# Gates of a mixture of experts spread over the partitions by DMA

### What does this kernel compute?

```python
x = hidden_states.reshape(-1, h)                      # 1024 tokens, 128 channels
scores = jax.nn.sigmoid(x @ router_weight.T)
_, top_idx = jax.lax.top_k(scores + expert_bias[None, :], 6)
top_scores = jnp.take_along_axis(scores, top_idx, axis=1)
probs = top_scores / (jnp.sum(top_scores, axis=-1, keepdims=True) + 1e-20)
...
valid = pos < CAP                                     # place of the pair in its expert
hmid = jax.nn.gelu(jnp.einsum('ech,ehf->ecf', xs, w1), approximate=True)
y = jnp.einsum('ecf,efh->ech', hmid, w2)
pair_w = jnp.where(valid, probs, 0.0)                 # the gate of a token and an expert
out = out.at[token_of].add(y_pair * pair_w)
shared = jax.nn.gelu(x @ sw1.T, approximate=True) @ sw2.T
return out + shared
```

### Which lines change?

The transposed gates are written once for a half of the tokens, in 64 partitions of a tile in SBUF, in full precision. For each gated step, two DMAs on the queue of SyncE read one expert's row (1 x 512) 64 times over and write it to 64 partitions of one of four buffers `GB`. The multiply takes its second operand from there. The matmul with `spread64`, the four ScalarE copies that build it, the doubling of the gates ahead of the transpose and the split into two parts behind it are gone.

```diff
-        GG = sb("gates_tok", [P, 4, 2 * E0])
+        GG = sb("gates_tok", [P, 4, E0])
...
-        H1, at = carve(E0 * HID0, 2, 512)
+        NG = 4
+        GB, at = carve(0, NG, 512)
+        H1, at = carve(at, 2, 512)
+        gates_rows, at = carve(at, B * T)
...
+            for i in range(2 * GATED1):
+                hf, m = divmod(i, GATED1)
+                if m == 0:
+                    sp.wait_ge(sig["gT_set"], hf + 1)
+                if i >= NG:
+                    v = i - NG
+                    sp.wait_ge(sig["hg"], v // GATED1 * STEPS1 + v % GATED1 + 1)
+                for j in range(2):
+                    row = gates_rows[2 * m + j:2 * m + j + 1, hf * HALF:(hf + 1) * HALF]
+                    sp.dma_start(GB[j * E0:(j + 1) * E0, i % NG, :],
+                                 row.unsqueeze(1).broadcast_to([1, E0, HALF])).then_inc(gates_in[i % NG], 16)
...
                         three(bank(6 + i % 2), w1, m, hThi[:, t], hTlo[:, t], True, True).then_inc(sig["mA"], 1)
-                        if m < GATED1:
-
-                            if i >= 2:
-                                pe.wait_ge(sig["hg"], i - 1)
-                            mm(bank(4 + i % 2), spread64[:, m * P:(m + 1) * P], gT[:, t], start=True, stop=True)\
-                                .then_inc(sig["mG"], 1)
...
-            def spread(k):
-
-                a = E0 // 4
-                if k == 0:
-                    act.wait_ge(load["attn"], 16)
-                copy(spread64[:].rearrange("p (e d) -> p e d", d=HID0)[:, k * a:(k + 1) * a, :],
-                     w("half64")[:, k * a:(k + 1) * a].unsqueeze(2).broadcast_to([P, a, HID0]))\
-                    .then_inc(sig["spread_set"], 1)
...
-                g = GG[:].rearrange("p j (k e) -> p j k e", k=2)
                 pos = PS[:, 2 + hf, 256:512].rearrange("p (j e) -> p j e", j=4)
-                link(stt(g[:, :, 0, :], pos, float(CAP0), wts[:], ALU.is_lt, ALU.mult))
-                cp(g[:, :, 1, :], g[:, :, 0, :]).then_inc(sig["gg_set"], 1)
+                stt(GG[:], pos, float(CAP0), wts[:], ALU.is_lt, ALU.mult).then_inc(sig["gg_set"], 1)
...
-                g = gT[:, hf * HALF:(hf + 1) * HALF]
-                link(cp(g, PS[:, GT1[hf], :]))
-                tt(g[64:128, :], PS[64:128, GT1[hf], :], g[64:128, :].bitcast(F32), ALU.subtract)\
-                    .then_inc(sig["gT_set"], 1)
+                g = gates_rows[:, hf * HALF:(hf + 1) * HALF]
+                cp(g[0:E0, :], PS[0:E0, GT1[hf], :]).then_inc(sig["gT_set"], 1)
...
                     if m < GATED1:
-                        dve.wait_ge(sig["mG"], i // STEPS1 * GATED1 + m + 1)
-                        tt(Hg[:, i % 2, :], H1[:, i % 2, :], PS[:, 4 + i % 2, :], ALU.mult).then_inc(sig["hg"], 1)
+                        n = i // STEPS1 * GATED1 + m
+                        dve.wait_ge(gates_in[n % NG], 32 * (n // NG + 1))
+                        tt(Hg[:, i % 2, :], H1[:, i % 2, :], GB[:, n % NG, :], ALU.mult).then_inc(sig["hg"], 1)
```

More of the change, by code:

```diff
@@ L34 @@
               ("headmask", H), ("gain", 8)],
-    "attn": [("wp0", C), ("router0", E0), ("ebias0", E0), ("earlier", P), ("half64", E0), ("ctx2", B * 2 * KEYS),
+    "attn": [("wp0", C), ("router0", E0), ("ebias0", E0), ("earlier", P), ("ctx2", B * 2 * KEYS),
              ("wq2", C), ("wk2", C), ("wv2", C), ("wo2", C), ("wq4", C), ("wk4", C), ("wv4", C), ("wo4", C),
@@ L170, in flamingo_blocks @@
         REGION = 5800
-        with nc.sbuf_tensor("spread64", [P, E0 * HID0], F32R) as early:
-            spread64 = early
         region = sb("region", [P, REGION])
@@ L224, in flamingo_blocks @@
         load_ints = sem("load_ints")
+        gates_in = [sem(f"gates_in{k}") for k in range(NG)]
         stored = sem("stored")
-        names = """consts half_set gain_set spread_set rows_set ints_cast dve_step pool_step
+        names = """consts half_set gain_set rows_set ints_cast dve_step pool_step
             ln_var ln_rstd ln_h ln_T hT hT_hi hT_lo w_hi w_lo h_hi h_lo out_ready resid
@@ L230, in flamingo_blocks @@
             o_tok pv_out oT_mm oT_set q_mm q_set sc_mm sc_max sc_less sc_sub sc_exp sc_sum sc_norm PT_mm PT_set pv_mm
-            r1_mm r1_exp sel_set pos_mm gg_set ggT_mm gT_set mA mG h1 hg hg_used acc_evac
+            r1_mm r1_exp sel_set pos_mm gg_set ggT_mm gT_set mA h1 hg hg_used acc_evac
             ss_set ss_pw l3_mm l3_sub l3_exp g3_set g3T_mm g3T_set bc_mm xe_set xe_hi xe_lo xe_used w3_hi w3_lo qk_set vT_set v3_mm v3_set
@@ L620, in gates_transpose @@
                 for j in range(4):
-                    m = tr(bank(GT1[hf])[:, j * P:(j + 1) * P], GG[:, j, :], ident)
+                    m = tr(bank(GT1[hf])[0:E0, j * P:(j + 1) * P], GG[:, j, :], ident)
                 m.then_inc(sig["ggT_mm"], 1)
@@ L627, in experts1 @@
                 w2 = [a.rearrange("p (m k) -> p m k", k=C) for a in (w2hi[:], low["moe0b"][:])]
-                pe.wait_ge(sig["spread_set"], len(CUT1) - 1)
                 pe.wait_ge(sig["oT_set"], B)
@@ L1223, in _ @@
                     A(O[:, 2 * b:2 * b + 2, :], O[:, 2 * b:2 * b + 2, :], ACT.Exp).then_inc(sig["q0_exp"], 1)
-                    spread(b)
             act.wait_ge(sig["kT_mm"], 1)
@@ L1878, in layout @@
         "router0": f["L0_ffn_router_weight"].T, "ebias0": rows(f["L0_ffn_expert_bias"]),
-        "earlier": (p[:, None] < p).astype(np.float32), "half64": (p[:, None] % E0 == np.arange(E0)).astype(np.float32),
+        "earlier": (p[:, None] < p).astype(np.float32),
         "wq2": f["L1_xattn_w_q"].T, "wk2": f["L1_xattn_w_k"].T, "wv2": f["L1_xattn_w_v"].T, "wo2": f["L1_xattn_w_o"].T,
```

### What did one profiled run look like?

How to read it: one execution, slowest core, us unless ns; L and a number is a source line. 1 busy time by engine, 2 the same in 40 slices (tenths; PEclk the granted TensorE clock), 3 DMA queues, 4 the chain that set the end, 5 groups by cost and what they waited for, 6 DMA issues and landing times.

```text
span 592.2 us, 7005 instructions
## 1 busy us (share of the span) xinstructions
PE 497.3 (84%) x2352; PEld 375.6 (63%) x2352; DVE 343.5 (58%) x857; ACT 243.1 (41%) x507; POOL 240.8 (41%) x196
## 2 busy tenths in 40 slices
PE   4847628999999969993699896797999999969797
PEld 2636526778777837783366564585777568837587
DVE  5596585744474445766533375667485460279953
ACT  1333403576767644630122433102444347534342
POOL 1081663677887732402356557303342000024420
PEclk9975558999999997975599998798899599988979
DMA  8300000000000046000000000002000000000001
GB/s 361 157 0 1 0 1 1 1 2 0 2 1 1 0 162 267 1 1 1 0 1 1 0 1 1 0 2 97 1 1 1 1 0 1 1 0 2 2 0 37
DMA packets 2195, 16.39 MB, mean 28 GB/s; under 512 B 368, under 2 KB 1008, under 8 KB 1264
## 3 DMA queue, kind: packets, MB, share of 16 engines
q1 hardware_dynamic: 2160, 15.94, 6.7%
HBM read 15.42 MB, written 0.52 MB: 27 GB/s over the span
## 4 chain that ended last, share of the span: by engine, by line
PE 53%; DVE 18%; POOL 17%; issue 8%; ACT 3%; DMA 1%; POOLq 0%; DVEq 0%; ACTq 0%
POOL rounded_scores L394 10%; POOL rounded_probsT L394 5%; PE banks L709 5%; PE banks L746 4%; PE banks L847 4%; PE banks L716 3%; PE banks L896 3%; PE banks L848 3%; PE banks L849 3%; PE banks L838 2%; DVE v L1450 2%; DVE smax L1599 2%; PE banks L586 2%; PE banks L990 2%; PE banks L1042 2%
## 5 line engine op out<-in xcount | busy, mean ns | idle before, releaser
L347 POOL TENSOR_TENSOR ln_rstd<-ln_var_eps,half_neg 128x2 f32<-128x2 f32 x32 | 22.6, 706 | 172.5 <-DVE ln_var_eps L1381 172.4
L1552 DVE TENSOR_TENSOR scores<-region,banks 128x512 f32<-128x512 f32 x64 | 43.6, 686 | 51.5 <-POOL rounded_scores L394 28.8
L394 POOL TENSOR_TENSOR rounded_scores<-scores,rounded_probsT 128x512 fp32r<-128x512 f32 x45 | 58.6, 1303 | 21.7 <-ACT rounded_probsT L1259 21.5
L1253 ACT ACTIVATE region<-banks 128x512 f32<-128x512 f32 x68 | 40.7, 598 | 49.8 <-PE banks L648 49.8
L1190 ACT ACTIVATE scores<-scores 128x512 f32<-128x512 f32 x48 | 30.3, 631 | 53.0 <-DVE scores L1600 30.1
L716 PEld LDWEIGHTS banks<-in_first,scores 128*128 128x128 f32 x192 | 26.2, 156 | 35.4 <-issue 18.2
L1259 ACT CAST rounded_probsT<-scores 128x512 fp32r<-128x512 f32 x68 | 41.7, 614 | 11.7 <-DVE scores L1552 9.2
L1410 DVE SCALAR_TENSOR_TENSOR in_first<-banks,tanh_gain,in_first 128x256 f32<-128x256 f32 x32 | 15.2, 476 | 46.0 <-PE banks L967 30.7
L716 PE MATMUL banks<-in_first,scores 128*128 128x128 f32 x192 | 33.2, 302 | 9.6 <-ACT scores L1190 5.5
L1280 ACT CAST rounded_probsT<-scores 128x512 fp32r<-128x512 f32 x32 | 19.8, 619 | 51.4 <-PE banks L849 35.1
L1701 DVE TENSOR_TENSOR scores<-banks,hT 128x512 f32<-128x512 f32 x32 | 21.8, 690 | 31.1 <-PE banks L838 29.0
(11 more groups left out here) (286 smaller groups left out, 1264.1 us busy)
## 6 DMA issues: line engine op xcount, KB each, us to landing
in_moe0a<-p_moe0a SPq DMA_DIRECT2D x1, 2176.0 KB, 12.0
in_moe0b<-p_moe0b SPq DMA_DIRECT2D x1, 2176.0 KB, 16.7
w_high<-p_mixw SPq DMA_DIRECT2D x1, 2080.0 KB, 7.8
in_moe0a<-p_moe2a SPq DMA_DIRECT2D x1, 2048.0 KB, 12.3
in_moe0b<-p_moe2b SPq DMA_DIRECT2D x1, 2048.0 KB, 17.6
w_high<-p_gqa SPq DMA_DIRECT2D x1, 1408.0 KB, 5.6
in_first<-p_first SPq DMA_DIRECT2D x1, 1228.0 KB, 5.3
in_attn<-p_attn SPq DMA_DIRECT2D x1, 993.0 KB, 7.3
```

What stands on the lines that cost most here:

```text
L394: tt(Hlo[i % 3], Hg[:, i % 2, :], Hhi[i % 3].bitcast(F32), ALU.subtract).then_inc(sig["h_lo"], 1)
L1253: A(H1[:, i % 2, :], PS[:, 6 + i % 2, :], ACT.Gelu_apprx_tanh).then_inc(sig["h1"], 1)
L1552: tt(Hg[:, i % 2, :], H1[:, i % 2, :], PS[:, 4 + i % 2, :], ALU.mult).then_inc(sig["hg"], 1)
```

### How long did it take before?

| what | value |
|---|---|
| time, median of 3 runs | 589.8 us (589.62 to 594.93) |
| profiled execution: span | 592.2 us |
| PE, busy | 497.3 us (84%) |
| VectorE (DVE), busy | 343.5 us (58%) |
| ScalarE (ACT), busy | 243.1 us (41%) |
| GpSimd (POOL), busy | 240.8 us (41%) |
| L1253, ScalarE gelu | 68 times, mean 598 ns |
| L1259, ScalarE rounding copy | 68 times, mean 614 ns |
| L1552, VectorE multiply by the gates | 64 times, mean 686 ns |
| L394, GpSimd subtraction | 45 + 23 times, means 1303 and 1296 ns |
| L1198, ScalarE, `spread64` | 4 times, median 1027 ns |
| L1516, VectorE copy of the gates | 2 times, median 293 ns |
| largest load, 2176 KB | 12.0 us from issue to landing |

### Did it help?

New time over old: 1.684, so slower.

| | before | after |
|---|---|---|
| time, median | 589.71 us (4 runs) | 992.64 us (4 runs, 990.41 to 995.69) |
| ratio | | 1.684, 95% interval 1.673 to 1.695 |
| profiled execution: span | 592.2 us | 988.6 us |

The account below looks back on a forecast made before the run. The prediction took the loop of VectorE's held multiply, ScalarE's copy and GpSimd's subtraction to bound the gated steps, 1.95 us against 1.62, with the DMAs hidden. Its sum was 589.8 + 21 - 1 = 610 us, between 601 and 625.

Parts of the forecast that it names:

- TensorE sets the pace before: First expert layer: seven matmuls fill a 1.62 us step; six would need 1.39 us, 14.8 us less in all, not expected.
- The DMAs write 256 KB in a step: Gates DMAs in each gated step: 1.4 us even at 181 GB/s, fitting into 1.95; four buffers cover the latency.
- The way out: Gates DMAs: if copies out of one partition run slower than 131 GB/s, they set the pace, time going towards 630 us.
- The multiply, with both operands in SBUF, is held behind GpSimd's subtraction: Gated steps: VectorE's multiply waits until GpSimd is through, so a step takes 1.95 us against 1.62.
- its sum for two steps: Loop of the held multiply, ScalarE's rounding copy and GpSimd's subtraction: 3.90 us for two steps, 1.95 for one.
- The price of 21 us: Held multiply over the gated steps: 64 x 0.33 = 21 us added to the kernel before.
- the prediction's two cases: Gated steps: multiply held behind GpSimd, 610 us in all; or not held, 577 us.
- If the multiply isn't held: Gated steps, other side: loop of 2.85 us for two steps, 1.43 for one, 12 us shorter, 577 us.
- Less work ahead of the layer: Ahead of the first expert layer: four ScalarE copies, mostly hidden, and a 0.29 us VectorE copy give back about 1 us.
- Range 601 to 625, 0.87 for slower: Whole kernel: 610 us, between 601 and 625; chances 0.07 faster by over 1%, 0.06 within 1%, 0.87 slower by over 1%.

### Why was the prediction wrong?

The time rose by 403 us, from 589.7 to 992.6, where 610 was forecast. The direction was right, the size was not, by a factor of twenty. The main cause is the reading side of the DMAs: each of them reads one expert's row of 2 KB 64 times, so all 16 DMA engines read through the same narrow place of SBUF, called a door here, at 27 GB/s for all of them together (33 GB/s on the mean, as the engines overlap at the change from one group of four partitions to the next). The 256 KB of a gated step take 8.0 us against a step of 1.62 us before. With each DMA reading 64 rows from 64 partitions instead (the gates of other experts, but the packets and their targets unchanged), the kernel took 604.9 us: 388 of the 403 us are gone. With each DMA still reading one row 64 times, but the rows of successive DMAs four partitions apart, it took 720.6 us (one run) at 71 GB/s, so the narrow place belongs to a group of neighbouring partitions and not to a row or a partition.

Point by point:

- *TensorE sets the pace before, 1.62 us for seven matmuls; without the seventh it would need 1.39.* Right for steady steps. With reads from 64 partitions and the multiply's gates taken from PSUM a step took 1.42 us.
- *The DMAs write 256 KB in a step and even at 181 GB/s need 1.4 us, so they stay hidden.* This is the step that failed. The rate was taken from a load from HBM into 128 partitions, and given to a DMA that reads all its bytes out of one partition. Measured: 33 GB/s. The load of 2176 KB in 12.0 us ran at 186 GB/s (the prediction's 181 and 131 are in units of 1024 bytes), so the DMAs of the gates were 5.6 times slower. With reads from 64 partitions no multiply waited for a DMA, so a step of 1.9 us does hide them once the reads are spread, and the four buffers are enough. The way out was named (if copies out of one partition run slower than 131 GB/s the DMAs set the pace), but priced at 630 us without a rate. At the measured rate the sum would have been 64 x (8.0 - 1.6) = 410 us more, so 1,000 us. The Trainium skill, page "SBUF — State Buffer", section "Door 1: The DMA port swizzle", states 27.2 GB/s for each port. By that figure a step's 256 KB take 9.6 us, an estimate of 1,100 us in all. The trace has 8.0 us for a step, as DMAs for neighbouring groups overlap for a moment; the measured number stands.
- *The multiply, with both operands in SBUF, is held behind GpSimd's subtraction; a step takes 1.95 us.* The mechanism was right, and it showed once the DMAs read from 64 partitions: a step took 1.90 us, the held multiply ended 0.55 us behind the subtraction (forecast 0.53), and taking the gates from PSUM instead was worth 21 us (604.9 against 584.0). Not every multiply is held, as the prediction had it, but one of two (1.70 and 0.68 us in turn); its sum for two steps, 3.90 us against the measured 3.80, holds only one of them too. The price of 21 us was too high. It was meant against the kernel before, and there the runs show 14 us (604.9 against 591.0), since the steps before took 1.79 us on the mean and not 1.62, and 2.02 with reads from 64 partitions; that the change of place is worth 21 us against PSUM is another comparison, for which the prediction's two cases are 33 us apart (610 and 577). The Trainium skill says it on the page "SBUF — State Buffer", section "Who interferes with whom": a VectorE instruction with two SBUF inputs excludes a GpSimd instruction that reads SBUF, and the second one waits for the first. The trace agrees: the multiply that started 0.13 us after a subtraction took 1.70 us. In the changed kernel itself none of this shows, since its multiplies, 8 us apart, meet no subtraction.
- *If the multiply isn't held, 64 x 0.19 = 12 us are won.* Half of it. With reads from 64 partitions and the gates in PSUM the kernel was 7.0 us faster than before (584.0 against 591.0, ratio 0.990, interval 0.987 to 0.994). The step of 1.62 us held in about 30 of the 64 gated steps; in the others VectorE's other work (weights of the second half, residuals, norms) sets the pace, and one matmul less changes little there. 30 x 0.2 is 6 us.
- *Less work ahead of the layer gives back about 1 us.* Right: with reads from 64 partitions the first multiply started at 93.0 us and not at 94.5.
- *Range 601 to 625, 0.87 for slower.* The range held only the part that the rows could price; the unmeasured rate of the new kind of transfer deserved a long upper tail.

TensorE's granted clock was 0.52 to 0.60 in the layer, mostly the lower level of 1.2 GHz. It had been 0.55 in the stretch ahead of the layer (70 to 95 us, TensorE busy for 12 of 25 us), and where it rose to 1.00 before, it now stayed low; matmuls then start 0.43 us apart and not 0.23. It isn't the cause: TensorE was idle for 316 us ahead of the first of the three matmuls with the second weights, mostly waiting for GpSimd's low parts, behind VectorE, behind the DMAs. Two windows of the changed kernel, ahead of the layer and in it (window, length, busy time of PE, PEld, DVE, ACT, POOL, granted clock, DMA share, GB/s):

```profile
70.00:95.00 25.00, 12.08 (x42) 9.82 (x42) 16.21 (x39) 3.29 (x7) 14.13 (x6) 0.55 0.20 6
...
200.00:300.00 100.00, 37.44 (x79) 23.84 (x80) 8.90 (x16) 14.48 (x26) 16.41 (x13) 0.52 0.87 33
```

How the 403 us divide, by the runs: about +388 the reads through one door (with all that waits behind them, the lower clock included), +21 the multiply's second operand in SBUF, -6 the saved matmul and the rest. Not tried was a source in HBM or copies of the gates in several groups of partitions, and so it stays open how fast this change would be with the true gates and wide reads; and whether partitions further apart than a group of four share a door.

### What carries over to other kernels?

Price a DMA at its reading end too: look at how many partitions it reads, and whether they are neighbours, and not only at how many it writes. A broadcast by DMA out of one partition looks like a write of 128 KB to 64 partitions, but it is a read of 128 KB out of one; with 2 KB packets ending at 13 in a microsecond it can't feed a loop of 2 us with 256 KB. And before a PSUM operand of VectorE is moved into SBUF, look whether GpSimd runs beside it: here that cost 21 us, and the matmul that it saved gave 7.

### What did the runs show of the hardware?

- DMA packets of 2 KB between two places in SBUF took 0.08 us at the least, 0.154 us (median) when 64 partitions were read, 0.54 us with reads from rows four partitions apart, and 1.08 us when all engines read from neighbouring partitions. A DMA engine that stands at a narrow door counts as busy in the DMA share (0.87 at 33 GB/s, against 0.80 at 180 GB/s): the share alone doesn't tell a full queue from a slow one, the GB/s beside it does.
- Where the DMAs were slow, their issue was too: an issue of a gates DMA on SyncE took 4.7 us (median), against 0.55 us at the least, and 0.60 us (median) when 64 partitions were read. The row of the changed kernel (ns min/median/max):

```profile
L331 SPq DMA_DIRECT2D region<-region x128: 553/4708/4909, 88.4 to 590.6; - x128
```

- DMA traffic of 180 GB/s within SBUF left VectorE's and GpSimd's operations as long as they were (0.69 and 1.30 us).
- With 64 partitions read and 64 written a packet took 0.154 us. 16 engines at that pace would carry 213 GB/s (an estimate), about eight times the 27 GB/s of one group of four, though 64 partitions are sixteen such groups. That would fit doors which two groups share, on the reading or on the writing side; no run here tells which, or whether.
